# Waiting for every scattered row and every pad before the first expert block, with the pads written early from two queues

## The chip, the cores and the metric

One core of a Trainium2 chip runs the whole program. The metric is device microseconds of one execution; 808.24 us is the median of three runs of the kernel before (807.85 to 809.13).

## What is computed

Two layers on x of shape (4, 1024, 256): a cross-attention, a mixture of eight experts, a second cross-attention, and a quantised feed-forward. The change touches the hand-over to the experts:

```python
logits = xf @ w_router
probs = jax.nn.softmax(logits, axis=-1)
topk_w, topk_idx = jax.lax.top_k(probs, TOP_K)          # TOP_K = 2 of 8 experts
mask = jax.nn.one_hot(topk_idx, NUM_EXPERTS, dtype=xf.dtype)
weights = jnp.sum(topk_w[..., None] * mask, axis=1)
h = jax.nn.gelu(jnp.einsum('te,ieh->tih', xf, w1) + b1)
out = jnp.einsum('tih,ihe->tie', h, w2) + b2
out = jnp.sum(out * weights[..., None], axis=1)
```

xf are the 4096 normalised tokens of 256 numbers; the hidden width is 1024. The kernel computes an expert only for the tokens that chose it.

## The kernel before

The program is written by hand for each engine, with semaphores between them; what an engine does stands in the order of its own section of the code.

**Setup phase.** The tokens go through in eight parts of 512 (PARTS, each 4 x 128 rows). For each part the first cross-attention and the layer norm are computed, the router picks two experts a token, and POOL sends each chosen row to the DRAM table `sent` (function `send`, line 643): eight indirect DMAs of 128 rows a part, 64 in all. A row is 530 words of 2 bytes (1,060 bytes: the fp16 high and low halves of the token, its expert weights, its number). The table has a region of 4096 + 256 rows for each expert. `x_slot` holds the target rows and is made on DVE (line 1177). Each scatter counts up `rows_sent[s]`, s = part mod 2, by 16. All part stages are staggered: while POOL sends part u, the other engines work on later parts; the weights of the experts come in and are split into fp16 halves meanwhile.

**Tables.** After the last part DVE and PE count the picks. DVE writes `pad_row` (line 1232), the row behind each expert's last token, and after that `block_expert` and `block_row` (line 1258, semaphore `tables`): for each of 39 blocks of 256 rows its expert and its first row in `sent`.

**Pads.** An expert's last block is seldom full, so 256 rows of zeros with token numbers that point behind the real ones are written behind its last row: one DMA of 265 KB from `zrow` for each of the eight experts (function `pads`, lines 404 to 410), and a ninth, early, for the void block (line 448). All count up `pads_sent`.

**Expert blocks.** SP loads block n with a transposing DMA of 256 rows of `sent` into `bxT` (function `load_block`, line 467), two blocks being held at a time, and their weights and numbers into `meta` (`load_meta`). PE multiplies by w1 (`widen_block`), ACT does the gelu, DVE splits it, PE multiplies by w2 (`narrow_block`), ACT weights it, and POOL adds it to `x1_rows` in DRAM by an indirect DMA. From block 8 + 5 on, the second layer's tiles are worked in between the blocks. The L1 weights are loaded, turned to ternary values and written back in blocks 0 to 6.

**SP's order at the hand-over.** After its last store of x1, SP waits for the rows of six parts (WHOLE = 6; lines 463, 464), for `tables` (465), and then issues block 0, its meta, `b2_rows` (line 509, the bias that PE waits for before block 0), block 1, its meta and two weight loads. In the loop over blocks it issues block n + 4 after PE has finished widening block n + 2. Behind that, in blocks 0 to 3 (PADS), it issues two pads each; before it issues block 16 (n = 12) it waits for all rows and pads (lines 550 to 553); so does it before the transposes of the ternary weights (n = TURNS).

```python
            sp.wait_ge(b2_saved, 32)
            for s in range(2):
                sp.wait_ge(rows_sent[s], SENT // PARTS * WHOLE)
            sp.wait_ge(tables, 1)
```

SENT is 16 x 4 x 2 x 8 / 2 = 512, the value of each `rows_sent` when four parts have landed.

Of the kernel before, what the change touches and what calls it, by code (L numbers as in the profile page):

```python
# [32 lines left out]
E, TOP, H = 8, 2, 1024  # L33
# [4 lines left out]
PARTS = TILES // TJ  # L38
# [18 lines left out]
PERIODS = PARTS + 4  # L57
TILE0 = FIRST + 5
SUMS, MEANS, QUANTS, TURNS = (0, 1, 2), 3, (3, 4, 5), 6
PADS, WHOLE = (0, 1, 2, 3), 3 * PARTS // 4  # L60
STEPS = TILE0 + TILES + 2
TAIL = NBLK - TILE0 - 1
LATE, LATE_DOWN = 14, 23
# [30 lines left out]
def build(nc, x, ctx_in, w0, b0, wr, w1, b1, w2, b2, wk, wv, bv, wq, bq, wo, bo, wg, wu, wd, out):  # L94
# [7 lines left out]
    with ExitStack() as keep:  # L102
# [3 lines left out]
        def sem(name):  # L106
            return keep.enter_context(nc.semaphore(name))

        def pair(name):

            return [sem(f"{name}{s}") for s in range(ST)]
# [157 lines left out]
        rows_sent = pair("rows_sent")  # L269
# [6 lines left out]
        zeros_made, count_mm, tables, pads_sent = sem("zeros_made"), sem("count_mm"), sem("tables"), sem("pads_sent")  # L276
# [21 lines left out]
        SENT = 16 * TJ * TOP * PARTS // 2  # L298
# [27 lines left out]
        def unit_at(n, stage_name):  # L326

            k, rest = divmod(n - FIRST - AT[stage_name], PER)
            return k if not rest and 0 <= k < UNITS else None

        def tile_at(n):

            return n if 0 <= n < TILES else None
# [40 lines left out]
        def block_rows(rows_ap, row):  # L374
            return rows_ap[bass.ds(row, BLK), :].rearrange("(h p) c -> p h c", p=P)
# [28 lines left out]
        def pads(eng, experts):  # L404

            eng.wait_ge(zeros_made, 1)
            eng.wait_ge(pads_placed, 1)
            for e in experts:
                row = eng.value_load(pad_row[0:1, e:e + 1], min_val=0, max_val=E * REGION - BLK)
                eng.dma_start(block_rows(sent, row), zrow[:]).then_inc(pads_sent, 16)  # L410
# [3 lines left out]
        def _(sp):  # L414
# [45 lines left out]
                        load_piece(4 * part_at(n, "weights") + q)  # L460

            sp.wait_ge(b2_saved, 32)
            for s in range(2):
                sp.wait_ge(rows_sent[s], SENT // PARTS * WHOLE)
            sp.wait_ge(tables, 1)

            def load_block(n):

                row = sp.value_load(block_row[0:1, n:n + 1], min_val=0, max_val=VOID)
                sp.dma_start_transpose(out=bxT[n % ST][:].bitcast(U16), in_=sent[bass.ds(row, BLK), 0:2 * D])\  # L470
                  .then_inc(bx_in[n % ST], 16)

            def load_meta(n):

                row = sp.value_load(block_row[0:1, n:n + 1], min_val=0, max_val=VOID)
                if n >= 2:
                    sp.wait_ge(by_out, 32 * (n - 1))
                sp.dma_start(meta[n % 2][:], block_rows(sent, row)[:, :, 2 * D:ROW]).then_inc(meta_in[n % 2], 16)

            def load_x2(k):  # L480

                sp.wait_ge(by_out, 32 * (FIRST + PER * k))
                if k >= XBUFS:
                    sp.wait_ge(out_done[(k - XBUFS) % 2], 16 * ((k - XBUFS) // 2) + 16)
                sp.dma_start(xe[k % XBUFS][:], unit_rows(x1_rows, k)).then_inc(x1_in[k % 2], 16)

            def output(k):

                sp.wait_ge(xo_made, TPU * k + TPU)
                sp.dma_start(unit_rows(out_rows, k), xe[k % XBUFS][:]).then_inc(out_done[k % 2], 16)  # L490

            def turned_inner(t):

                sp.wait_ge(hq_made, t + 1)
                if t:
                    sp.wait_ge(down_mm, t if t <= TAIL else t - 1)
                sp.dma_start_transpose(out=turned_of(t), in_=integers_of(t)).then_inc(hqT_made[t % 2], 16)

            def turned_integers(k):

                sp.wait_ge(xq_made, k + 1)
                if k:
                    sp.wait_ge(up_mm, 2 * TPU * k)
                sp.dma_start_transpose(out=xqT[:].rearrange("p j k n -> p (j k) n"),
                                       in_=xq[:].rearrange("p j d -> p (j d)")).then_inc(xqT_made[k % 2], 16)

            load_block(0)
            load_meta(0)
            sp.dma_start(b2_rows[:], b2_halves).then_inc(b2_back, 16)
            load_block(1)  # L510
            load_meta(1)

            def tern_in_piece(i):

                n = i % 6
                if i >= 2:
                    sp.wait_ge(tern_sum if i < 8 else tern_quant, i - 1 if i < 8 else i - 7)
                w = (wg, wu, wd)[n // 2]
                sp.dma_start(tern_shape(tern[i % 2], n), tern_piece(w, n)).then_inc(tern_in[i % 2], 16)

            def tern_out_piece(n):

                sp.wait_ge(tern_quant, n + 1)
                sp.dma_start(tern_piece(tern_rows[n // 2], n), tern_shape(ternq[n % 2], n)).then_inc(tern_saved[n % 2], 16)
# [3 lines left out]
            for n in range(2, 4):  # L528
                sp.wait_ge(hid_mm, PAIRS * (n - 1))
                load_block(n)  # L530

            for n in range(NBLK):
                if unit_at(n, "load") is not None:
                    load_x2(unit_at(n, "load"))
                if tile_at(n - TILE0 - 1) is not None:
                    turned_inner(n - TILE0 - 1)
                if unit_at(n, "store") is not None:
                    output(unit_at(n, "store"))
                if 0 < n < NBLK - 1:
                    load_meta(n + 1)  # L540
                if n + 1 in SUMS:
                    tern_in_piece(2 * SUMS.index(n + 1))
                    tern_in_piece(2 * SUMS.index(n + 1) + 1)
                if n + 1 in QUANTS:
                    tern_in_piece(6 + 2 * QUANTS.index(n + 1))
                    tern_in_piece(6 + 2 * QUANTS.index(n + 1) + 1)
                if n in QUANTS:
                    tern_out_piece(2 * QUANTS.index(n))
                    tern_out_piece(2 * QUANTS.index(n) + 1)
                if n + 4 == 4 * WHOLE - 8:  # L550
                    for s in range(2):
                        sp.wait_ge(rows_sent[s], SENT)
                    sp.wait_ge(pads_sent, 16 * E + 16)
                if n + 4 < NBLK:
                    sp.wait_ge(hid_mm, PAIRS * (n + 3))
                    load_block(n + 4)
                if unit_at(n, "turn_xq") is not None:
                    turned_integers(unit_at(n, "turn_xq"))
                if n in PADS:
                    pads(sp, range(2 * PADS.index(n), 2 * PADS.index(n) + 2))  # L560
                if n == TURNS:
                    for s in range(2):
                        sp.wait_ge(tern_saved[s], 16 * 3)
                        sp.wait_ge(rows_sent[s], SENT)
                    sp.wait_ge(pads_sent, 16 * E + 16)
                    for w, turned in enumerate((wgT, wuT, wdT)):
                        sp.dma_start_transpose(out=turned[:], in_=tern_rows[w]).then_inc(tern_back, 16)
            load_x2(15)
# [129 lines left out]
        def _(act):  # L698
# [142 lines left out]
                    high_half(4 * more + 3)  # L841


            act.wait_ge(tables, 1)

            def gelu_pair(n, p, e):
# [1057 lines left out]
```

## Time and profile before

| | |
|---|---|
| median of three runs | 808.24 us (807.85 to 809.13) |
| profiled execution | 808.26 us, of which 806.5 us from its first to its last instruction (the span) |
| PE busy | 701.5 us, 87% of the span |
| DVE, ACT, POOL busy | 560.2, 512.8 and 347.4 us |
| mean granted TensorE clock | 0.892 |
| 64 scatters of POOL (line 643) | 70.4 us busy |
| eight pads and the void pad | 265 KB each, 2.6 us from issue to landing (median) |

All times below are microseconds from the start of the span of the one profiled execution. "Busy" of an engine is the time in its own instructions; POOL's scatter is busy while it makes the descriptors, and the data land later. SPq and ACTq are the instruction streams that issue DMAs. The chain of waits goes back from the last instruction to what released each step; its "issue" pieces are time in which nothing that the profile shows was waited for.

### The profile page before, as it was taken

How to read it: one execution, taken by the hardware profiler on the slowest of the kernel's cores; microseconds unless marked ns; L12 is line 12 of the kernel's file. 1: busy time of each engine (PE TensorE's matmuls, PEld its weight loads, DVE VectorE, ACT ScalarE, POOL GpSimd, SP SyncE). 2: the span in 40 equal slices, each digit the busy share in tenths (PEclk: the TensorE clock that was granted, in tenths of full speed). 3: DMA queues.
4: the chain of work that ended last, by engine and by line, in shares of the span. 5: the costliest groups of instructions: out<-in, count | busy, mean ns of one | idle time of the engine just before them, and what ended most of it. 6: DMA issues, size and time to landing. Idle time of an engine off the chain costs nothing.

```text
span 806.5 us, 18251 instructions
## 1 busy us (share of the span) xinstructions
PE 701.5 (87%) x5240; PEld 562.0 (70%) x5240; DVE 560.2 (69%) x1661; ACT 512.8 (64%) x992; POOL 347.4 (43%) x638
## 2 busy tenths in 40 slices
PE   5686767661999999999999999999999999997665
PEld 4555656551888888888887887887888888884322
DVE  3659888863566544365778778778778778777884
ACT  4677566530435633555877877877877877875865
POOL 1332667777133322454544544534534535535310
PEclk9796555555999999999999999999999999999777
DMA  7646577233669773433344434444444435434233
GB/s 253 192 143 219 186 221 229 100 122 115 163 159 205 174 130 64 68 42 61 62 80 73 81 73 74 80 74 76 84 69 76 91 62 81 73 48 74 59 65 79
DMA packets 154574, 88.31 MB, mean 109 GB/s; under 512 B 104924, under 2 KB 149615, under 8 KB 154481
## 3 DMA queue, kind: packets, MB, share of 16 engines
q1 hardware_dynamic: 139889, 67.95, 34.3%
q0 software_dynamic: 14304, 18.92, 13.8%
q8 instruction: 50, 0.82, 0.4%
q14 instruction: 43, 0.35, 0.2%
q10 hardware_dynamic: 288, 0.27, 0.1%
HBM read 33.50 MB, written 31.32 MB: 80 GB/s over the span
## 4 chain that ended last, share of the span: by engine, by line
PE 67%; DVE 13%; POOL 5%; issue 5%; ACT 5%; DMA 4%; SPq 1%; ACTq 0%; DVEq 0%; POOLq 0%
PE ps L1493 65%; POOL sent L643 3%; PE ps L1496 2%; DMA sent<-rows,x_slot 2%; DVE stat L1067 2%; POOL x_rows L671 1%; DMA xa<-in_x 1%; DVE hm L1355 1%; ACT xn L725 1%; DVE xa L1116 1%; ACT w1h L716 1%; ACT pr L756 1%; DMA stage<-in_L_ffn_w 1%; DVE w1l L1131 1%; DVE nt L1093 1%
## 5 line engine op out<-in xcount | busy, mean ns | idle before, releaser
L671 POOL DMA_INDIRECT x_rows<-by,meta x78 | 125.8, 1613 | 281.0 <-ACT by L864 248.7
L1493 PE MATMUL ps<-bxT,w1h 128*128 128x256 f16 x1248 | 208.5, 274 | 7.9 <-issue 7.9
L1493 PE MATMUL ps<-bxT,w1l 128*128 128x256 f16 x624 | 171.0, 274 | 0.0
L1493 PE MATMUL ps<-w2h,hidh 128*128 x624 | 170.5, 273 | 0.0
L1493 PE MATMUL ps<-w2l,hidh 128*128 x624 | 170.1, 273 | 0.0
L1493 PE MATMUL ps<-w2h,hidl 128*128 x624 | 170.1, 273 | 0.0
L853 ACT ACTIVATE hid<-ps,bcols 128x256 f32<-128x256 f32 x312 | 127.4, 469 | 50.0 <-PE ps L1493 48.0
L1269 DVE CAST hidh<-hid 128x512 f16<-128x512 f32 x156 | 69.4, 445 | 104.5 <-ACT hid L853 55.6
L1493 PEld LDWEIGHTS ps<-bxT,w1h 128*128 x1248 | 121.2, 98 | 29.4 <-issue 8.0
L1271 DVE TENSOR_TENSOR hidl<-hid,hidh 128x512 f16<-128x512 f32 x156 | 108.0, 692 | 5.4
L643 POOL DMA_INDIRECT sent<-rows,x_slot x64 | 70.4, 1100 | 40.2 <-DVE x_slot L1177 21.4
L1493 PEld LDWEIGHTS ps<-w2h,hidh 128*128 128x128 f16 x624 | 61.7, 99 | 12.4
L1493 PEld LDWEIGHTS ps<-bxT,w1l 128*128 x624 | 61.5, 98 | 7.4
L1493 PEld LDWEIGHTS ps<-w2l,hidh 128*128 128x128 f16 x624 | 61.1, 98 | 7.7
L1493 PEld LDWEIGHTS ps<-w2h,hidl 128*128 128x128 f16 x624 | 61.1, 98 | 7.1
L864 ACT ACTIVATE by<-ps,meta 128x256 f32<-128x256 f32 x78 | 32.3, 463 | 44.4 <-PE ps L1493 44.4
L626 POOL TENSOR_TENSOR w2l<-stage,w2h 128x1024 f16<-128x1024 f32 x16 | 33.9, 2133 | 54.3 <-ACT w2h L716 54.3
L901 ACT ACTIVATE xn<-xe_all,nt 128x255 f32<-128x255 f32 (+1 forms) x64 | 34.9, 592 | 34.0 <-POOL nt L683 33.1
L1493 PE MATMUL ps<-wuT,xqT 128*128 128x512 bf16 x128 | 40.9, 406 | 13.1 <-DVE w1h L1347 6.5
L1496 PE MATMUL ps<-ident,xn 128*128 128x128 f32 x192 | 37.7, 353 | 14.1 <-ACT xn L725 5.1
L678 POOL TENSOR_TENSOR nt<-nt 128x2 f32<-128x2 f32 x96 | 40.3, 420 | 22.3 <-DVE nt L1285 17.3
L1496 PEld LDWEIGHTS ps<-ident,xn 128*128 128x128 f32 x192 | 31.0, 186 | 21.6 <-ACT xn L725 7.9
(201 smaller groups left out, 1283.2 us busy)
## 6 DMA issues: line engine op xcount, KB each, us to landing
stage<-in_L_ffn_w SPq DMA_DIRECT2D x32, 512.0 KB, 5.6
xa<-in_x SPq DMA_DIRECT2D x8, 512.0 KB, 4.6
x_rows<-xa SPq DMA_DIRECT2D x8, 512.0 KB, 6.3
xe_all<-x_rows SPq DMA_DIRECT2D x16, 256.0 KB, 2.9
out<-xe_all SPq DMA_DIRECT2D x16, 256.0 KB, 2.4
sent<-zrow SPq DMA_DIRECT2D x9, 265.0 KB, 2.6
xe_all<-in_L_ffn_w_gate SPq DMA_DIRECT2D x4, 512.0 KB, 5.1
xe_all<-in_L_ffn_w_up SPq DMA_DIRECT2D x4, 512.0 KB, 5.0
```

What stands on the lines that cost most here:

```text
L626: g.tensor_tensor(lo[:, weight_at(q), :], staged(q), hi[:, weight_at(q), :], ALU.subtract)\
L643: g.indirect_dma_start(sent, bass.IndirectOffsetOnAxis(x_slot[s][:, n:n + 1], 0), rows[s][:, n // TOP, :], None).then_inc(rows_sent[s], 16)
L671: g.indirect_dma_start(x1_rows, bass.IndirectOffsetOnAxis(tail_ids(meta[n % 2][:], U32)[:, h, :], 0), by[:, h, :], None, compute_op=ALU.ad ...
L678: step(g.tensor_tensor(t, y, y, ALU.mult))
L853: last = a.activation(hid[nth % 2][:, c, :], ps[:, nth % 3, c * BLK:(c + 1) * BLK], ACT.Gelu_apprx_tanh, bias=bcols[:, bass.ds(e * KH + (3 ...
L864: last = a.activation(by[:, h, :], by_ps[:, h, :], ACT.Copy, scale=tail_f32(meta[n % 2][:])[:, h, bass.ds(e, 1)])
L901: last = a.activation(dst[:, j, 0:width], src[:, j, 0:width], ACT.Identity, bias=numbers[:, 4, j:j + 1], scale=numbers[:, 1, j:j + 1])
L1067: last = v.bn_stats(stat[:, j, :], src[:, j, :])
L1269: o.did(v.tensor_copy(hidh[:, c, :], hid[nth % 2][:]))
L1271: v.tensor_tensor(hidl[:, c, :], hid[nth % 2][:], hidh[:, c, :], ALU.subtract).then_inc(hid_split, 1)
L1493: return nc.tensor.matmul(out_, lhsT, rhs, start=first, stop=last)
L1496: return nc.tensor.matmul(out_, in_, identity, start=True, stop=True, is_transpose=True)
```

## The change

SP no longer waits for six parts. Right after its last store of x1 it writes the pads of experts 0 to 3, and ACT writes those of experts 4 to 7 after its last setup instruction, before it waits for the tables. SP then waits for the tables, reads block 0's row number, and before it issues the load of block 0 it waits for all nine pads and for the rows of all eight parts. The pads in blocks 0 to 3, the wait before block 16 and the second wait before the ternary transposes are taken out.

```diff
-PADS, WHOLE = (0, 1, 2, 3), 3 * PARTS // 4
...
             sp.wait_ge(b2_saved, 32)
-            for s in range(2):
-                sp.wait_ge(rows_sent[s], SENT // PARTS * WHOLE)
+            pads(sp, range(0, E // 2))
             sp.wait_ge(tables, 1)
 
             def load_block(n):
 
                 row = sp.value_load(block_row[0:1, n:n + 1], min_val=0, max_val=VOID)
+                if n == 0:
+                    sp.wait_ge(pads_sent, 16 * E + 16)
+                    for s in range(2):
+                        sp.wait_ge(rows_sent[s], SENT)
                 sp.dma_start_transpose(out=bxT[n % ST][:].bitcast(U16), in_=sent[bass.ds(row, BLK), 0:2 * D])\
                   .then_inc(bx_in[n % ST], 16)
...
-                if n + 4 == 4 * WHOLE - 8:
-                    for s in range(2):
-                        sp.wait_ge(rows_sent[s], SENT)
-                    sp.wait_ge(pads_sent, 16 * E + 16)
                 if n + 4 < NBLK:
                     sp.wait_ge(hid_mm, PAIRS * (n + 3))
                     load_block(n + 4)
...
-                if n in PADS:
-                    pads(sp, range(2 * PADS.index(n), 2 * PADS.index(n) + 2))
                 if n == TURNS:
                     for s in range(2):
                         sp.wait_ge(tern_saved[s], 16 * 3)
-                        sp.wait_ge(rows_sent[s], SENT)
-                    sp.wait_ge(pads_sent, 16 * E + 16)
...
+            pads(act, range(E // 2, E))
             act.wait_ge(tables, 1)
```

On SP, at the hand-over from the last store of x1 (`x_rows<-xa`) to block 0, there stood before (`bxT<-sent` is the block, `meta<-sent` its weights, `b_rows<-b_halves` the bias):

```order
L423 DMA x_rows<-xa 128x4x256 [waits x1_made] x3
L469 TENSOR_LOAD block_row [waits rows_sent1,tables,rows_sent0,b2_saved]
L469 ISA x2
L470 ISA
L470 DMA_TRANSPOSE bxT<-sent 128x4x256
L475 TENSOR_LOAD block_row
L475 ISA x2
L478 ISA
L478 DMA meta<-sent 128x2x18
L509 DMA b_rows<-b_halves 2x2048
```

and now, from the fourth of four pads (`sent<-zrow`) on:

```order
L408 TENSOR_LOAD pad_row
L408 ISA x2
L409 ISA
L409 DMA sent<-zrow 128x2x530
L467 TENSOR_LOAD block_row [waits tables]
L467 ISA x2
L472 ISA [waits rows_sent1,rows_sent0,pads_sent]
L472 DMA_TRANSPOSE bxT<-sent 128x4x256
L477 TENSOR_LOAD block_row
L477 ISA x2
L480 ISA
L480 DMA meta<-sent 128x2x18
```

The load of the row number comes ahead of the wait for rows and pads, and block 0's DMA, its meta and all that SP issues later stand behind it.

On ACT, between the last instruction of the setup phase and the first gelu, there stood before:

```order
L776 ACTIVATE pe_<-glog 128x32 [waits logit_max]
L954 TENSOR_LOAD block_expert [waits tables]
L954 ISA x2
L853 ISA [waits hid_mm]
L853 ACT_TABLE_LOAD
```

and now, the first of the four pads and what follows the last:

```order
L770 ACTIVATE pe_<-glog 128x32 [waits logit_max]
L408 TENSOR_LOAD pad_row [waits pads_placed,zeros_made]
L408 ISA x2
L409 ISA
L409 DMA sent<-zrow 128x2x530
...
L409 DMA sent<-zrow 128x2x530
L949 TENSOR_LOAD block_expert [waits tables]
L949 ISA x2
L848 ISA [waits hid_mm]
L848 ACT_TABLE_LOAD
```

Four pads with their loads stand ahead of ACT's wait for the tables; nothing else on ACT moved.

## Rows read from the trace of the kernel before

**Rows 1.** The page, part 4: the chain that ended last, by engine and line.

```profile
PE 67%; DVE 13%; POOL 5%; issue 5%; ACT 5%; DMA 4%; SPq 1%; ACTq 0%; DVEq 0%; POOLq 0%
PE ps L1493 65%; POOL sent L643 3%; PE ps L1496 2%; DMA sent<-rows,x_slot 2%; DVE stat L1067 2%; POOL x_rows L671 1%; DMA xa<-in_x 1%; DVE hm L1355 1%; ACT xn L725 1%; DVE xa L1116 1%; ACT w1h L716 1%; ACT pr L756 1%; DMA stage<-in_L_ffn_w 1%; DVE w1l L1131 1%; DVE nt L1093 1%
```

**Rows 2.** The chain in order of time, 175 to 215 us: start, us, what.

```profile
181.09 2.47 DMA sent<-rows,x_slot
...
190.70 0.15 DVE pad_row L1232
...
194.10 0.19 DVE block_row L1258
194.38 0.47 SPq L469
...
195.25 0.46 issue
195.71 1.37 SPq L470
...
198.42 1.79 DMA b_rows<-b_halves
...
201.35 13.75 PE ps L1493 x106
```

**Rows 3.** SP's own waits, 150 to 300 us: total us, times, longest us.

```profile
SPq L464 <- DMA sent<-rows,x_slot: 16.8, 1, 16.8
SPq L465 <- DVE block_row L1258: 10.7, 1, 10.7
```

**Rows 4.** POOL's timeline, last part's scatters: start, us, instruction, [idle before].

```profile
194.19 0.99 POOL L643 DMA_INDIRECT sent<-rows,x_slot  x1 [0.87 <-POOL rows L634]
195.49 0.97 POOL L643 DMA_INDIRECT sent<-rows,x_slot  x1 [0.30 <-issue]
...
203.15 0.97 POOL L643 DMA_INDIRECT sent<-rows,x_slot  x1 [0.30 <-issue]
```

**Rows 5.** Windows of 11 us: busy of PE, PEld, DVE, ACT, POOL; PEclk, DMA share, GB/s.

```profile
223.00:234.00 11.00, 11.00 (x99) 9.32 (x97) 6.78 (x10) 4.09 (x11) 3.13 (x3) 1.00 0.69 150
256.00:267.00 11.00, 11.00 (x99) 9.30 (x98) 7.12 (x13) 6.50 (x12) 3.40 (x3) 1.00 1.13 217
```

**Rows 6.** PE's waits after its first block began, up to 700 us: total us, times, longest.

```profile
PE ps L1493 <- ACT xT L890: 1.4, 2, 0.7
```

**Rows 7.** Line 643 from issue to landing: 183 to 206, 202 to 206, 88 to 94 us.

```profile
DMA to landing us min/median/max: 2.5/2.6/6.1
DMA to landing us min/median/max: 4.9/5.5/6.1
DMA to landing us min/median/max: 2.7/5.8/7.0
```

**Rows 8.** ACT's timeline around the hand-over.

```profile
186.31 0.23 ACT L776 ACTIVATE pe_<-glog 128x32 f32<-128x32 f32 x1 [1.62 <-DVE glog L1137]
204.21 1.28 ACT L853 ACT_TABLE_LOAD   x1 [17.67 <-PE ps L1493]
```

**Rows 9.** The pads: SP's timeline in block 0, then lines 409 and 410.

```profile
227.91 1.57 SPq L410 DMA_DIRECT2D sent<-zrow  x2
...
L409 SPq TENSOR_LOAD <-pad_row x8: 267/273/288, 227.2 to 261.9; - x8
...
L410 SPq DMA_DIRECT2D sent<-zrow x8: 387/396/418, 227.9 to 263.0; - x8
...
DMA to landing us min/median/max: 2.5/2.6/4.3
```

**Rows 10.** Windows of 2 us, columns as in rows 5.

```profile
187.00:189.00 2.00, 0.00 (x0) 0.00 (x0) 1.79 (x16) 0.00 (x0) 1.60 (x2) 0.50 0.37 136
197.00:199.00 2.00, 0.00 (x0) 0.00 (x0) 0.00 (x0) 0.00 (x0) 1.70 (x2) 0.50 0.99 267
201.00:203.00 2.00, 1.65 (x8) 1.20 (x9) 0.00 (x0) 0.00 (x0) 1.53 (x2) 0.50 0.96 237
```

## The prediction

> **What bounds the kernel now.** I read the chain of waits first. By engine it is 67% PE, nearly all of it the matmul line of the expert blocks [rows 1]: the program is a setup phase, a handover, 39 expert blocks on PE, and a tail. So I looked at two things: what sets the moment at which PE starts the first block, and whether PE has any slack after that.
>
> The handover stands in [rows 2]. The last step of the tables (block_row) runs on DVE at 194.10 us, SP loads the row of block 0 at 194.38, starts its transposing DMA at 195.71, starts the load of b2_rows at 198.42, which lands 1.79 us later, and PE starts at 201.35. From the start of block 0's DMA to PE's first matmul is 201.35 - 195.71 = 5.64 us. SP's own waits [rows 3] say why it was not earlier: at line 464 (rows of six parts) it waited until 183.6, then 10.7 us at line 465 for the tables. The tables came last; the rows of parts 0 to 5 had long landed.
>
> POOL was not done by then [rows 4]. It sends a part's rows with eight scatters, one after another, some 1.28 us apart (195.49 to 203.15 is six steps). The eight of the last part start between 194.19 and 203.15, so seven of them start after block 0's row was asked for. The kernel before starts PE at 201.35 while POOL is still sending.
>
> After the start there is no slack on PE. In two stretches of 11 us among the blocks that have the pads and the L1 weights beside them PE is busy 11.00 of 11.00 us at granted clock 1.00 [rows 5], and over 201 to 700 us the waits charged to it after its first matmul sum to 1.4 us [rows 6]. Whatever moves PE's start moves the blocks, and the tail behind them, one for one.
>
> **The change, part by part.**
>
> *The wait for all rows before block 0: +10.5 us, on the path.* SP now reads block 0's row number first and then waits for all 64 scatters and nine pads. The last scatter starts at 203.15; nothing in the change makes POOL earlier: the part's x_slot and POOL's pace are as before. What I need is how long after its start it lands. Over the 16 scatters from 183 to 206 us the landing is 2.5 / 2.6 / 6.1 us (least, median, most) [rows 7]. The 6.1 belongs to the very last two (4.9 to 6.1), which today share the DMA engines with two 512 KB weight loads and the transposes of blocks 0 and 1; those are all queued on SP behind the new wait, so that company is gone. In 171 to 181 us the last scatter of part 5 ran nearly alone and the wait for it ended 2.47 us after its start [rows 2]. I take 2.6: 203.15 + 2.6 = 205.75. From the end of the wait to the start of the transposing DMA remains what stands between SP's last register step and it, 0.46 us [rows 2]: 206.2, against 195.71 before. That is +10.5 us, and the 5.64 us from there to PE are unchanged in kind: PE would start near 211.85. The bounds for the landing are 2.5 and 7.0, the most seen among scatters that ran beside stage loads [rows 7]; that is -0.1 to +4.4 us.
>
> Against this the Trainium skill, page "DMA: Bandwidth & Descriptors", section "Anatomy of one DMA — SWDGE (gpsimd) path", gives a DMA issued by GpSimd a fixed cost of about 2.0 us plus its bytes over 436 GB/s. If its clock is started at the end of POOL's instruction (204.12), 135.7 KB would be an estimate of 2.3 us, and the wait would end at 206.4 instead of 205.75: the sum would be +11.2 and the time 819.4. The trace has it smaller (2.47 from the start of an instruction of 0.97 is 1.5 us from its end), so the trace's figure stands.
>
> *What is queued behind that wait.* On SP: meta of block 0, b2_rows, block 1 and its meta, the first weight loads. PE waits for b2_rows and block 0, both inside the 5.64 us. ACT and DVE wait for PE. The weight loads shift with the blocks that use them. Nothing else comes up late.
>
> *The pads, four on SP and four on ACT, moved ahead of the tables: 0 us, hidden behind POOL's sends.* They need pad_row, made at 190.70 to 190.85 [rows 2]. ACT has ended its last instruction of the setup phase at 186.54 and does nothing until 204.21 [rows 8]; SP has only its wait. In the old place two pads take 1.57 us from the start of the first DMA to the end of the second [rows 9], a DMA instruction itself 0.40, so the step is 1.17 us; the first load is 0.7 us ahead of the first DMA, and the fourth DMA of each queue starts 0.7 + 3 x 1.17 = 4.2 us after 190.9, at 195.1. SP then finds the tables ready. The transfers: a scatter of 128 rows costs 0.37 us of all 16 DMA engines (a share of 0.37 in the 2 us with two scatters' 136 GB/s x 2 us = 272 KB [rows 10]); a pad has 256 rows of the same 1,060 bytes, so 0.74 us, and eight cost 5.9 us. POOL's scatters go on taking 0.37 of every 1.28 us, 29%, which leaves 0.71 for the pads: 5.9 / 0.71 = 8.3 us, from 191.6 to 199.9, and with the receipt (2.6 us to land [rows 9] less 0.74) 201.8. That is 4 us before the last scatter lands. If that cover were gone the pads would be the later wait: see the second case below. POOL's pace doesn't suffer: with the DMA engines 0.96 to 0.99 busy [rows 10] its scatters kept their 1.28 us [rows 4].
>
> *The pads and the waits taken out of the blocks: 0 us.* Two pads with their loads hold SP some 2.3 us (227.2 to 229.5 [rows 9]) in each of blocks 0 to 3, but PE is never idle there [rows 5, 6]. The old waits at block 12 and before the transposed weights were met long before.
>
> *Clock: 0 us.* PE is idle in 197 to 199 us and its granted clock is 0.50 there (the lower level, 1.2 GHz), still so in its first microseconds at 201 to 203 [rows 10], and 1.00 later [rows 5]. With ten more idle microseconds ahead of the start, that slow first stretch comes once in either kernel.
>
> **Sum.** 808.26 us (the profiled execution; span 806.5) + 10.5 = 818.8. The median of the three runs is 808.24, so against it **818.7 us**.
>
> **The rivals.**
>
> *The pads or the crowded queue end last (chance 0.22).* Three queues feed the same DMA engines for some ten microseconds. For it: scatters beside other traffic landed in 5.8 us at the median at 88 to 94 us [rows 7], and eight pads at once have never been seen; one pad took up to 4.3 us [rows 9]. Against it: the engines have 29% demand from POOL and the count above leaves 4 us. Price: a last landing of 5.8 to 7.0 gives +13.7 to +14.9, 821.9 to 823.1. If pads and scatters moved at no more than the 237 GB/s of 201 to 203 us [rows 10], the 8 x 271 KB and ten scatters' 1.36 MB after 191.6 would need 14.9 us, to 206.5, and with a receipt of 1.9 us SP would be released at 208.4: +13.1, 821.3. It decides once the drain passes 203.9 us. The Trainium skill, same page, section "Issuing engines are not separate DMA queues", says that DMAs from several engines interleave on the same 16 and that spreading them saves only issue time; on that the second queue buys nothing of the drain, and this rival is where its price would show.
>
> *The delay is given back in the blocks (chance 0.01; not slower, about 808.2).* The pads' transfers and SP's 2.3 us a block leave blocks 0 to 3, and POOL's last sends no longer run beside the first block. If these had held PE up by 10.5 us in all, the end would stand still. The place is 201 to 278 us and the point is PE idle time there of more than 9 us; what the rows have is 1.4 us in the whole loop [rows 6] and none in these stretches [rows 5]. All of it given back would still leave 817.3.
>
> *The change doesn't take hold (chance 0.01, within 0.2%).* If the last scatter landed before SP's load of block 0's row, the wait would cost nothing. It would need the eight sends to be out by 192.6, and they start 1.28 us apart from 194.19 on [rows 4].
>
> **How the numbers follow.** The forecast has 0.75 and a range of its own of 817.5 to 820 (a landing of 2.5 to 3.5 us, and the spread of the runs, 807.85 to 809.13). The whole range takes in the 1.4 us that could come back in the blocks and that spread, down to 817.0, and a landing of 7.0, up to 823.1; what is left out is a part of the second case and the two small ones. A measurement of this kernel can tell about 0.2% (1.6 us) from no change. Both likely cases are slower by over 1%, 0.97 together; the two cases without change have 0.01 each, so within 0.2% has 0.02; 0.01 is left for faster, for which I see no mechanism.
>
> **What would show it.** Right: SP's wait for the rows ends near 205.7 and is charged to the scatters; block 0's DMA starts near 206.2 and PE near 211.9; PE's stretch from there to the tail is as long as before (201.35 to about 698); the last scatter lands in 2.5 to 3 us; all pads landed by 202. Wrong: the wait charged to a pad, or a last scatter at 5 us or more (the second case); PE starting before 210; gaps in PE's blocks or a tail of another length.

## Result and the profile after

| | before | after |
|---|---|---|
| median on the same chip, 4 runs each | 808.68 us (807.85 to 809.52) | 818.91 us (817.87 to 820.35) |
| ratio | | 1.0128, 95% interval 1.0108 to 1.0147 |
| profiled execution (span) | 808.26 us (806.5) | 820.35 us (818.6) |

The kernel became 1.28% slower; 818.7 was forecast. The profiled execution after is the longest of its four, and part of what it shows is not the change, as the chain tells.

The chain of waits after, 175 to 230 us (start, us, what), to be held against [rows 2]:

```profile
204.64 3.65 DMA sent<-rows,x_slot
208.46 1.37 SPq L472
...
211.07 1.54 DMA b_rows<-b_halves
212.61 1.15 issue
213.76 6.83 PE ps L1488 x48
```

Line 472 of the changed kernel is block 0's DMA (470 before), 637 POOL's scatter (643), 1488 the matmul. The last scatter now stands in the chain: it starts at 204.64, is awaited for 3.65 us, block 0's DMA starts 0.17 us later, and PE 5.30 us after that. SP's own waits, 150 to 300 us, put the wait down to the scatters too, against the tables in [rows 3]:

```profile
SPq L406 <- DVE pad_row L1227: 24.2, 1, 24.2
SPq L471 <- DMA sent<-rows,x_slot: 8.0, 1, 8.0
```

The last scatter starts 1.49 us later than in [rows 4], though POOL's pace is the same. Of that, 1.40 us was there long before the changed code: the first scatter of all starts at 82.39 us in the chain before and at 83.79 here, in POOL's timeline:

```profile
82.39 1.89 POOL sent L643
```

```profile
83.79 1.89 POOL L637 DMA_INDIRECT sent<-rows,x_slot  x1 [6.75 <-DVE x_slot L1172]
```

So the span splits into three: 1.49 us from the setup phase of this one execution, 10.92 us in the handover (from the last scatter's start to PE is -1.80 us before and +9.12 after), and from PE's start to the end 604.8 us against 605.2. 1.49 + 10.92 - 0.31 = 12.1, which is 818.6 - 806.5. The medians lie 10.2 us apart. In the ten profiled executions of this document the stretch from PE's start to the end lasts 604.6 to 605.3 us: whatever moves PE's start moves the end. The blocks are as full as in [rows 5]: windows of PE, PEld, DVE, ACT and POOL busy, clock, DMA share and GB/s, moved by 12 us with PE's start. The DMA share is lower there now that the pads are gone (0.62 for 0.69, 0.80 for 1.13), and PE gained nothing from it.

```profile
235.00:246.00 11.00, 11.00 (x99) 9.30 (x98) 6.73 (x10) 4.08 (x11) 3.08 (x3) 1.00 0.62 144
268.00:279.00 11.00, 11.00 (x100) 9.28 (x98) 7.12 (x13) 6.48 (x12) 3.40 (x3) 1.00 0.80 196
```

PE's waits from 213 to 712 us, the count of [rows 6]: the first line is the handover, the second is unchanged.

```profile
PE ps L1488 <- issue: 18.8, 1, 18.8
PE ps L1488 <- ACT xT L885: 1.4, 2, 0.7
```

The pads did not behave as I had counted. Lines 408 and 409 of the changed kernel, their loads and DMAs, against [rows 9]:

```profile
L408 ACTq TENSOR_LOAD <-pad_row x4: 416/753/981, 192.4 to 196.9; - x4
L408 SPq TENSOR_LOAD <-pad_row x4: 397/698/835, 192.5 to 197.8; - x4
...
L409 SPq DMA_DIRECT2D sent<-zrow x4: 372/376/403, 194.0 to 198.7; - x4
...
DMA to landing us min/median/max: 3.6/5.5/8.0
```

A load of pad_row takes 0.4 to 1.0 us instead of 0.27, the first DMA on SP starts 1.7 us after pad_row is made (192.36), the fourth at 198.7, and a pad lands in 5.5 us, not 2.6. The last one takes the 8.0 us and lands at 206.7, 1.6 us before the last scatter (208.29). The window in which they drain, with the same columns as above (DMA share 1.01, 269 GB/s over 13 us):

```profile
194.00:207.00 13.00, 0.23 (x2) 0.09 (x2) 1.39 (x9) 0.00 (x0) 8.71 (x11) 0.50 1.01 269
```

The engines are full until about 206, where I had the pads drained by 199.9 and landed by 201.8. The time came out right although this term did not, so the experiments ask two things: is it the wait for rows that costs, or the pads; and what do the pads cost when nothing covers them.

### The profile page after: what moved, and what is told of

It reads as the page before. It is cut to its first block, busy times and chain, and to the rows that moved or that the text cites. A ratio compares the mean times of both kernels' runs of the same rounds, so it can differ in the third digit from the quotient of the medians.

```text
span 818.6 us, 18247 instructions
## 1 busy us (share of the span) xinstructions
PE 699.2 (85%) x5240; PEld 558.6 (68%) x5240; DVE 560.3 (68%) x1661; ACT 512.6 (63%) x992; POOL 347.5 (42%) x638
## 4 chain that ended last, share of the span: by engine, by line
PE 66%; DVE 13%; POOL 6%; issue 5%; ACT 5%; DMA 4%; SPq 1%; ACTq 0%; POOLq 0%; DVEq 0%
PE ps L1488 64%; POOL sent L637 4%; PE ps L1491 2%; DMA xa<-in_x 2%; DVE stat L1062 2%; POOL x_rows L665 1%; DMA sent<-rows,x_slot 1%; DVE w1l L1126 1%; DVE hm L1350 1%; DVE nt L1088 1%; DVE xa L1111 1%; DMA stage<-in_L_ffn_w 1%; DVE rows L1119 1%; ACT xn L719 0%; ACT pr L750 0%
## 5 line engine op out<-in xcount | busy, mean ns | idle before, releaser
L1488 PE MATMUL ps<-wuT,xqT 128*128 128x512 bf16 x128 | 40.5, 403 | 12.1 <-DVE w1h L1342 7.0
```

The costliest lines, as they stand in the source:

```text
L1488: return nc.tensor.matmul(out_, lhsT, rhs, start=first, stop=last)
```

## Experiments

In every table row the handover is PE's start less the start of POOL's last scatter in the profiled execution; this takes out what the setup phase of one execution adds. Ratios are against the kernel before on the same chip.

| run | median us | ratio, 95% interval | last scatter starts | it lands after | PE starts | handover |
|---|---|---|---|---|---|---|
| before | 808.68 | 1 | 203.15 | 6.1 | 201.35 | -1.80 |
| after | 818.91 | 1.0128 (1.0108 to 1.0147) | 204.64 | 3.65 | 213.76 | +9.12 |
| e1 rows only | 817.87 | 1.0128 (1.0107 to 1.0150) | 203.02 | 2.45 | 211.47 | +8.45 |
| e2 pads only | 817.05 | 1.0121 (1.0099 to 1.0143) | 202.58 | not awaited | 210.26 | +7.68 |
| e3 pads awaited, six parts | 817.04 | 1.0118 (1.0099 to 1.0137) | 203.44 | 4.7 | 212.03 | +8.59 |
| e4 one queue | 819.78 | 1.0148 (1.0127 to 1.0169) | 202.95 | 4.94 | 213.40 | +10.45 |
| e5 bias first | 818.45 | 1.0129 (1.0114 to 1.0145) | 204.11 | 4.99 | 212.68 | +8.57 |
| e6 before, bias first | 806.21 | 0.9978 (0.9969 to 0.9987) | 201.99 | 6.0 | 199.77 | -2.22 |
| e7 double pads | 827.38 | 1.0233 (1.0218 to 1.0249) | 202.40 | 9.9 | 222.24 | +19.84 |
| e8 pads only, on ACT | 812.42 | 1.0045 (1.0029 to 1.0061) | 201.6 | 7.7 | 204.32 | +2.7 |

### e1: the wait for all rows alone

The kernel before, with its pads where they were, and only this moved:

```diff
-            for s in range(2):
-                sp.wait_ge(rows_sent[s], SENT // PARTS * WHOLE)
             sp.wait_ge(tables, 1)
...
+                if n == 0:
+                    for s in range(2):
+                        sp.wait_ge(rows_sent[s], SENT)
```

> The wait for the rows of all eight parts before block 0 alone; the pads stay in blocks 0 to 3 as before. Theory (the price is POOL's last scatter, its start at about 203 to 204.6 us plus its landing): the delay stays, 817.5 to 818.8 us, and with no pads and no weight loads beside it the last scatter lands 2.4 to 2.7 us after its start instead of the 3.65 us of the changed kernel, so PE starts about 1 us earlier against that start. Rival (the pads and their crowded queue are what costs): most of the delay goes, 808.5 to 811.

The chain of this run, 186 to 225 us:

```profile
203.02 2.45 DMA sent<-rows,x_slot
205.49 0.02 SPq L470
205.56 0.05 SPq L471
205.60 0.46 issue
206.06 1.39 SPq L471
...
208.78 1.55 DMA b_rows<-b_halves
211.47 13.58 PE ps L1494 x107
```

The whole ratio is there without any early pad. The numbers of the forecast stand here almost one by one: release at 205.49 (205.75 forecast), block 0's DMA at 206.06 (206.2), PE at 211.47 (211.85). The theory stands: the rows suffice for the delay.

### e2 and e3: the early pads alone

e2 puts the early pads of the change on both queues and keeps the wait for six parts, with the wait for pads left before block 16; the pads in blocks 0 to 3 are taken out. e3 adds a wait for the nine pads before block 0.

```diff
             sp.wait_ge(b2_saved, 32)
+            pads(sp, range(0, E // 2))
             for s in range(2):
                 sp.wait_ge(rows_sent[s], SENT // PARTS * WHOLE)
...
+            pads(act, range(E // 2, E))
             act.wait_ge(tables, 1)
```

and in `load_block`, for e3 alone:

```diff
+                if n == 0:
+                    sp.wait_ge(pads_sent, 16 * E + 16)
```

> The early pads on two queues alone; block 0 waits for six parts as before, and for no pad. Theory: the early pads are hidden only while SP and the queues have something else to wait for; here SP's four pads (to about 197.5 us) push block 0's load back by 2 to 3 us and the load then shares the DMA engines with them, so 811 to 814. If the pads cost nothing wherever they stand, 808.5. Rival (the pads carry the delay of the changed kernel): 817 or more.

> Early pads on two queues, waited for before block 0, but the rows of six parts only. It shows when the pads are through. By the working of the prediction (all pads landed at 201.8 us, 4 us before the rows) 814.7. Reading the changed kernel's trace, the engines are full until about 205 us and the wait ends 1.5 to 2.5 us before the one for the rows: 816.5 to 817.5. Rival (pads end last): as the changed kernel, 818.9.

In e2 no wait was added, and the delay is nearly that of the change. My 811 to 814 was wrong, and the rival's 817 was met. The chain of e2, 186 to 225 us:

```profile
190.15 0.16 DVE pad_row L1232
190.40 0.66 SPq L409
...
197.19 0.93 SPq L470
198.15 0.15 SPq L470
198.50 10.92 DMA bxT<-sent
210.26 14.77 PE ps L1493 x113
```

SP is held by its four pads until 197.2, and then block 0's transposing DMA takes 10.92 us to land; its median over the 39 blocks is 3.3. The DMA engines are full meanwhile (a share of 1.15 from 198.5 to 209.4 us). The chain of e3 in the same stretch:

```profile
192.38 0.46 issue
...
197.42 9.20 DMA sent<-zrow
206.71 1.37 SPq L473
...
209.32 1.56 DMA b_rows<-b_halves
212.03 13.05 PE ps L1495 x101
```

Here the pads' own end is seen: 197.42 + 9.20 = 206.62, while the last scatter of the same run landed at 203.44 + 4.7 = 208.1. So the pads are through 1.5 us ahead of the rows, not 4. That, and the median of 817.04, agree with the second expectation for e3 and speak against the prediction's working.

The two waits cover each other: rows alone give a handover 10.3 us longer than before, pads alone 9.5 or 10.4, both together 10.9. Undoing either half of the change would have brought back next to nothing.

### e4: all eight pads on SP

```diff
-            pads(sp, range(0, E // 2))
+            pads(sp, range(0, E))
...
-            pads(act, range(E // 2, E))
```

> The changed kernel with all eight pads on SP. Theory: the DMA engines set the pace, not the queue; eight pads at 1.17 to 1.55 us apart start from 194 to 202 or 205 us and land at 205 to 208, so the wait ends within a microsecond of where it did: 818 to 819.5. Rival (the second queue is what keeps the pads off the path): the last pad lands 4 us or more after the last row, 822 or more.

The release stays with the scatters; chain, 186 to 225 us:

```profile
202.95 4.94 DMA sent<-rows,x_slot
207.91 0.03 SPq L471
...
213.40 11.64 PE ps L1487 x80
```

Its eighth pad starts at 201.4 and lands 6.1 us later, at 207.45, which is 0.44 us before the last scatter: here the pads end all but last. The median, 819.78, lies just above the theory's 818 to 819.5 and short of the rival's 822. The ratio overlaps that of the change, so the second queue has bought nothing that can be measured. The handover of the profiled execution is 1.3 us longer, all of it the landing of the last scatter (4.94 for 3.65); with two queues that landing took 4.7 and 4.99 in e3 and e5, so this is not shown to be the one queue's doing.

### e7: every pad twice

```diff
+    beside = nc.dram_tensor("beside", (E * BLK, ROW), U16, kind="Internal").ap()
...
                 eng.dma_start(block_rows(sent, row), zrow[:]).then_inc(pads_sent, 16)
+                eng.dma_start(block_rows(beside, e * BLK), zrow[:]).then_inc(pads_sent, 16)
...
-                    sp.wait_ge(pads_sent, 16 * E + 16)
+                    sp.wait_ge(pads_sent, 32 * E + 16)
```

> The changed kernel with every early pad followed by an equal one into a table of its own that nobody reads; block 0 waits for all of them. By the prediction's price of a pad (0.74 us of the DMA engines, 0.71 of them free) the drain takes 8.3 us more than the 201.8 it gave, so 210 and PE 2 us later than in the changed kernel: 820.5 to 821.5. By what the trace of the changed kernel shows (about 270 GB/s for pads and scatters together, through at 206.6) 2.2 MB more take 8 us: the wait ends at 214 to 215, 824 to 826. If pads lay wholly behind POOL's sends: 819.

Now the pads end last. SP's own waits, the last piece of the chain before block 0, and the drain in a window (columns as above):

```profile
SPq L473 <- DMA sent<-rows,x_slot: 9.5, 1, 9.5
SPq L474 <- DMA beside<-zrow: 4.5, 1, 4.5
```

```profile
200.36 16.41 DMA beside<-zrow
216.86 1.37 SPq L474
...
222.24 12.83 PE ps L1490 x93
```

```profile
193.00:215.00 22.00, 0.00 (x1) 0.00 (x0) 0.66 (x4) 0.00 (x0) 7.88 (x9) 0.50 1.07 242
```

The extra 2.17 MB cost 8.5 us against the median after, more than either expectation, at 242 GB/s over 22 us of full engines. By my price of a pad it would have been 2 us.

### e8: the early pads alone, all on ACT

The edit of e2, the pads of blocks 0 to 3 taken out too, with `pads(act, range(0, E))` in place of the two calls.

> As e2 (early pads that block 0 doesn't wait for, rows of six parts), but all eight pads on ACT, so that none stands ahead of block 0 on SP's queue. In e2 block 0's DMA started 2.8 us later than before and took 10.9 us to land instead of 3 to 5. Theory A (it lay behind SP's pads in the same queue): block 0 starts as early as before and lands in 4 to 6 us, PE within 3 us of before: 809 to 811. Theory B (the DMA engines are full, whichever queue the pads use): block 0 lands only as the pads drain, at 203 us or later: 812 to 816.

Chain, 186 to 215 us:

```profile
194.00 1.49 SPq L470
...
197.50 5.66 DMA b_rows<-b_halves
203.16 1.17 issue
204.32 10.72 PE ps L1492 x75
```

Neither theory alone. With no pad ahead of it on SP, block 0 starts at once and lands in 6.5 us, and PE now waits for the 8 KB of b2_rows, 5.66 us on full engines (a share of 1.11 from 197.5 to 203.2 us) instead of 1.79. PE's handover is 4.5 us longer than before, where e2 had 9.5; 812.42 is inside theory B's range, but the mechanism is half of each: by difference, about 5 us of e2's delay come from standing behind SP's own pads, and 4.5 from engines that are full for whoever uses them. The split is rough: it compares two single executions, and eight pads from one queue also come at another pace than four from each of two.

### e5 and e6: the bias ahead of block 0

The prediction left 5.64 us between block 0's DMA and PE as given. Part of it is the bias: b2_rows is issued behind block 0 and its meta, and PE loads its expert number only after it.

```diff
+            sp.dma_start(b2_rows[:], b2_halves).then_inc(b2_back, 16)
             load_block(0)
             load_meta(0)
-            sp.dma_start(b2_rows[:], b2_halves).then_inc(b2_back, 16)
```

> The changed kernel with the load of b2_rows issued ahead of block 0 and its wait, so that PE's wait for it and its register load lie in the shadow of the rows. Theory: PE then starts with the landing of block 0, 3.2 us after its DMA starts and some 0.2 more, instead of 5.3 to 5.6: about 2 us less, 816.5 to 817.3. Rival (PE waits for block 0 itself, the bias is hidden anyway): as the changed kernel, 818.5 to 819.5.

> The kernel before with the load of b2_rows issued ahead of block 0. Theory: block 0's DMA starts 0.5 us later, PE starts 3.4 us behind it instead of 5.6: 1.7 us less, a ratio of 0.998 to the kernel before. Rival (no change): a ratio of 1.000.

Chain of e5, 186 to 235 us:

```profile
204.11 4.99 DMA sent<-rows,x_slot
...
209.25 3.29 DMA bxT<-sent
212.54 0.14 issue
212.68 22.32 PE ps L1488 x183
```

PE now starts 3.43 us after block 0's DMA, as expected, 1.9 less than after. But the rows landed 1.3 us later in this execution (4.99 against 3.65), and the time did not follow: the median is 818.45 and the ratio 1.0129 for 1.0128, where the theory had 816.5 to 817.3. That expectation was missed, and the result lies at the rival's edge (818.5). Whether the later landing is this execution's or comes of the edit is not shown. Chain of e6, 186 to 215 us:

```profile
194.94 4.69 DMA bxT<-sent
199.63 0.14 issue
199.77 35.25 PE ps L1493 x297
```

In e6 block 0 needs 4.69 us beside the scatters, so PE starts 4.83 us after its DMA instead of 5.64, and the DMA starts 0.36 us later after the tables. The traces show a gain of 0.4 us in the handover. The measured ratio is larger, 0.9978 with 0.9987 at its upper end: 11 runs against 15, so it is faster than the kernel before and, by the ratios, than the one after; but 1.16 us of the 1.7 us by which its profiled span is shorter lie in a setup phase that the edit does not touch (last scatter at 201.99 for 203.15). How much of the measured gain is the edit's is left open. It keeps the old wait for six parts.

## Why the prediction was right, and where it was not

**The wait for the last scatter: right; its landing was taken 1.05 us too short.** The release of block 0 is the landing of POOL's last scatter, as the chain and SP's waits show, and POOL's pace did not move. e1 confirms the size with no pad beside it: 2.45 us where 2.6 was taken. In the changed kernel it is 3.65, outside the 2.5 to 3 that was to be the sign of being right, because the pads are still draining, a case that I had counted out. e3, e4 and e5 have 4.7 to 5.0 in much the same company, so this term varies by a microsecond and more between executions and comes up to the 5 us that was to be a sign of being wrong. The fixed cost that the Trainium skill gives in "DMA: Bandwidth & Descriptors", section "Anatomy of one DMA — SWDGE (gpsimd) path", is one of setup and completion handling together. Counted from the start of POOL's instruction, the page's rule is an estimate of 2.3 us, and e1's 2.45 agrees with that. Counted from the instruction's end, as the prediction tried it, it does not fit: from there e1 has 1.5.

**From the release to PE: 0.46 + 5.64 forecast, 0.17 + 5.30 measured.** Together 0.63 us less, which returned most of what the landing took: -0.63 + 1.05 = +0.42, hence 10.92 in the handover for 10.5 forecast. Two misses of opposite sign nearly cancelled, and that the sum is so near is in part this luck. Of the 0.63, some 0.4 can be placed: a piece of 0.46 us of "issue" stands ahead of block 0's DMA in e1 (205.60) and in [rows 2], and ahead of SP's first pad in e3 (192.38), so with early pads it is over before the rows land.

**The pads cost 0 us, through at 201.8: the pads did end ahead of the rows, but the working failed.** The mis-sized term is the pad's 0.74 us of the DMA engines, taken from a scatter that ran alone at a share of 0.37 with 136 GB/s, 367 GB/s if full. With three queues writing rows of 1,060 bytes together the engines are full at 242 to 269 GB/s, which makes a pad 1.0 to 1.1 us; e7 has 8.5 us for eight. [rows 10] had the sign of it: 267 GB/s at a share of 0.99. And the DMAs came 1.55 us apart rather than 1.17, since the loads of pad_row grew. Together the pads were through at 206.6 (e3), so the margin was 1.5 us and not 4. The second case was nearer than its chance says: its working at 237 GB/s had SP released at 208.4, mine had the pads landed at 201.8, and 206.6 is nearer to the rival's. Less its receipt of 1.9 us that is a drain to 204.7, past the 203.9 from which the pads were to decide. They still did not, because the last scatter landed later too beside the pads (4.7 us in e3, 2.45 in e1). So they did cost something, 0.7 us of the handover (9.12 against e1's 8.45), which the medians cannot tell. e7 shows that with twice the bytes it does decide. On the second queue the Trainium skill, "DMA: Bandwidth & Descriptors", section "Issuing engines are not separate DMA queues", says that it saves only issue time; e4 agrees (1.0148 on one queue, 1.0128 on two, intervals overlapping). e2 against e8 (9.5 and 4.5 us) shows what has to be added in this kernel: the queue matters to what is issued behind the pads on it.

**No cost for moving the pads: only under the wait for rows.** I named the work that hides them, and e2 shows what it costs without that cover: 9.5 us. I had not seen that SP's pads also push back what stands behind them on SP.

**Blocks, clock, tail: 0 us, right.** From PE's start to the end 604.8 us against 605.2; the granted clock at PE's start is 0.50 in either (201 to 203 us before, 213 to 215 after). The case of a delay given back fell.

## What to carry to other kernels

A transfer that costs nothing costs nothing only under the wait that covers it, so price it once with the cover gone: here rows and pads were each worth nearly the whole delay, and an experiment that undid one would have found no fault with it. Price a burst of DMAs by a window in which several queues write together, not by the share of one transfer alone. And before a wait is charged for what it waits for, look at what stands behind it in the same queue and could go ahead; here the bias could, which e6's time bears out in part and e5's does not.

## What the runs showed of the hardware

- Eight pads and POOL's last scatters on three queues filled the DMA engines at 269 GB/s (after), and twice the pads at 242 GB/s (e7), while two scatters, which make up all of the 136 GB/s, used a share of 0.37 [rows 10].
- While they were full, an 8 KB load took 5.66 us instead of 1.79 (e8), a transposing DMA behind four pads on its own queue 10.92 instead of 3.3 (e2), and the last scatter 3.65 to 5.0 instead of 2.45 (after, e3 to e5, against e1).
- Register loads of pad_row on SP and ACT took 0.4 to 1.0 us in this stretch; in the kernel before the same loads took 0.27. Busy DMA engines alone are not shown to be the cause: the first load on each queue took 0.64 us ahead of any pad (192.4 and 192.5 us, after), and in the kernel before no load of pad_row took over 0.29 us, though the share was 1.13 from 256 to 267 us, where the last of them stand [rows 5], [rows 9].
